# An FP4 quantiser's last subtraction on GpSimd instead of VectorE

### Which function is being tuned?

```python
def fp4_quant_dequant(x):                       # blocks of 16 along the last dimension
    xb = x.reshape(shape[:-1] + (shape[-1] // 16, 16))
    scale = jnp.maximum(jnp.max(jnp.abs(xb), axis=-1, keepdims=True) / 6.0, 1e-12)
    xn = xb / scale
    idx = jnp.searchsorted(_MID, jnp.abs(xn))   # nearest of 0, .5, 1, 1.5, 2, 3, 4, 6
    return (_GRID[idx] * jnp.sign(xn) * scale).reshape(shape)

gate = fp4_linear(x, w_gate)                    # both operands quantised
y = fp4_linear(x, w_up)
return fp4_linear(silu(gate) * y, w_down)       # H = 128, I = 352
```

### What does the change do?

The subtraction of `qm` from the rounded tile is made by GpSimd, just ahead of its product with the scale. VectorE signals `s_round` after the addition, and its part 4 is empty. GpSimd signals a new semaphore, `s_apart`, when it has read `qm`, and VectorE waits for it before it writes `qm` for the next quantisation.

```diff
-        s_round = sem("round")
+        s_round, s_apart = map(sem, ("round", "apart"))
...
                 pool.wait_ge(s_round, n_round[0])
+                link(nc.gpsimd.tensor_tensor(qr[k][:, 0:n], qr[k][:, 0:n], qm[:, 0:n], ALU.subtract))
+                pool.sem_inc(s_apart, 1)
                 nc.gpsimd.tensor_tensor(blocks(src), blocks(qr[k][:, 0:n]), spread_out(bscale[k], n), ALU.mult).then_inc(done, 1)
...
-                if part:
+                if part in (1, 2, 3):
                     dve.wait_ge(s_own["dve"], quant_count[-1])
-                elif k >= 2:
+                elif part == 0 and k >= 2:
                     dve.wait_ge(*quant_ends[k - 2])
+                if part == 2 and k:
+                    dve.wait_ge(s_apart, k)
...
                 elif part == 3:
-                    ins = nc.vector.tensor_tensor(rounded[:, 0:n], qa[:, 0:n], qm[:, 0:n], ALU.add)
+                    nc.vector.tensor_tensor(rounded[:, 0:n], qa[:, 0:n], qm[:, 0:n], ALU.add).then_inc(s_round, 1)
+                    return
                 elif part == 4:
-                    nc.vector.tensor_tensor(rounded[:, 0:n], rounded[:, 0:n], qm[:, 0:n], ALU.subtract).then_inc(s_round, 1)
                     return
```

### What does the profiler show before the change?

How to read it: one execution, slowest core, us unless ns; L and a number is a source line. 1 busy time by engine, 2 the same in 40 slices (tenths; PEclk the granted TensorE clock), 3 DMA queues, 4 the chain that set the end, 5 groups by cost and what they waited for, 6 DMA issues and landing times.

```text
span 489.9 us, 9126 instructions
## 1 busy us (share of the span) xinstructions
PE 436.6 (89%) x3454; PEld 244.7 (50%) x3454; DVE 390.0 (80%) x714; ACT 247.0 (50%) x406; POOL 100.8 (21%) x154
## 2 busy tenths in 40 slices
PE   8988888988899787968979999998669899999996
PEld 7577767575444342432543544563233433324775
DVE  4898989999688999999898888878697777903554
ACT  2610223311655435617536465775337366789883
POOL 4201212111322230400410102442210102212221
PEclk9899999999899999989999999999999999999999
DMA  5300000177038510000002730304830000000001
GB/s 152 98 2 3 1 0 2 36 170 184 1 91 182 118 44 0 2 2 0 2 0 59 168 81 2 82 2 113 191 84 1 2 0 2 1 1 1 23 21 45
DMA packets 30474, 24.14 MB, mean 49 GB/s; under 512 B 4896, under 2 KB 30176, under 8 KB 30432
## 3 DMA queue, kind: packets, MB, share of 16 engines
q1 hardware_dynamic: 29920, 23.50, 19.9%
q10 hardware_dynamic: 512, 0.07, 0.1%
HBM read 6.67 MB, written 4.19 MB: 22 GB/s over the span
## 4 chain that ended last, share of the span: by engine, by line
PE 52%; DVE 30%; ACT 7%; issue 5%; POOL 3%; DMA 1%; ACTq 0%; DVEq 0%; POOLq 0%
PE banks L1114 48%; DVE mx L1032 9%; DVE my L1032 4%; PE banks L1130 3%; ACT probs L766 3%; DVE xn L859 2%; DVE bst L850 2%; POOL rstd L582 2%; POOL probs L638 1%; DVE qr L942 1%; DVE xc L875 1%; DVE qa L936 1%; ACT xs L822 1%; DVE bmax L932 1%; DVE qr L944 1%
## 5 line engine op out<-in xcount | busy, mean ns | idle before, releaser
L766 ACT ACTIVATE probs<-banks 128x1024 f32<-128x1024 f32 (+2 forms) x160 | 143.2, 941 | 72.2 <-PE banks L1114 70.5
L1032 DVE TENSOR_REDUCE mx<-banks 128x2 f32<-128x1024 f32 (+2 forms) x112 | 122.9, 1142 | 21.4 <-PE banks L1114 20.8
L1114 PE MATMUL banks<-Ks,Qs 120*128 120x512 f16 (+3 forms) x384 | 92.8, 332 | 10.1 <-DVE mx L1032 6.6
L1114 PE MATMUL banks<-Qs,Ks 121*128 121x512 f16 (+3 forms) x384 | 82.0, 330 | 5.5 <-DMA Qs<-negm 2.5
L1114 PE MATMUL banks<-probs,vaug 128*32 128x512 f32 (+3 forms) x768 | 80.6, 497 | 6.0 <-POOL probs L638 5.5
L638 POOL TENSOR_SCALAR_AFFINE_SELECT probs<-probs 128x512 f32<-128x512 f32 x64 | 43.5, 683 | 188.8 <-ACT probs L766 188.6
L1114 PEld LDWEIGHTS banks<-Qs,Ks 121*128 121x128 f16 x384 | 29.4, 98 | 72.1 <-issue 20.5
L1114 PEld LDWEIGHTS banks<-Ks,Qs 120*128 120x128 f16 x384 | 36.2, 99 | 48.6 <-DVE mx L1032 15.3
L1032 DVE TENSOR_REDUCE my<-banks 128x2 f32<-128x768 f32 (+3 forms) x48 | 48.0, 1041 | 6.2 <-PE banks L1114 5.9
L1114 PE MATMUL banks<-zerob 128*128 128x128 bf16 x801 | 49.4, 223 | 2.8 <-POOL ident L549 1.8
L1114 PEld LDWEIGHTS banks<-zerob 128*128 128x128 bf16 x801 | 47.9, 100 | 7.5 <-issue 3.8
(11 more groups left out here) (163 smaller groups left out, 598.0 us busy)
## 6 DMA issues: line engine op xcount, KB each, us to landing
Qs<-rsplit SPq DMA_DIRECT2D x48, 128.0 KB
Ks<-rsplit SPq DMA_DIRECT2D x48, 128.0 KB
split_scratch<-split SPq DMA_DIRECT2D x24, 128.0 KB, 2.4
Qs<-split_scratch SPq DMA_DIRECT2D x16, 96.0 KB
Ks<-split_scratch SPq DMA_DIRECT2D x16, 96.0 KB
out_dram<-x SPq DMA_DIRECT2D x4, 256.0 KB, 2.3
x<-L_attn_x_dram SPq DMA_DIRECT2D x2, 256.0 KB, 2.9
cossin<-rotary_dram SPq DMA_DIRECT2D x1, 512.0 KB, 3.2
```

The source lines that it names most:

```text
L766: nc.scalar.activation(probs[k % 2][:, h0:h0 + nh, 0:w], src, ACT.Exp, scale=SCALE).then_inc(s_exp, 1)
L1032: nc.vector.tensor_reduce(dst, src, AX, ALU.max).then_inc(s_mx, 1)
L1114: return nc.tensor.matmul(o, l, r, start=start, stop=stop)
```

### How fast was the old version?

| | |
|---|---|
| median of three runs | 491.07 us |
| the profiled execution: time / span | 491.67 us / 489.9 us |
| TensorE (PE) busy | 436.6 us (89%) |
| VectorE (DVE) busy | 390.0 us (80%) |
| ScalarE (ACT) busy | 247.0 us (50%) |
| GpSimd (POOL) busy | 100.8 us (21%) |
| chain that ended last | PE 52%, DVE 30%, ACT 7%, issue 5%, POOL 3%, DMA 1% |

### Faster or slower?

New time over old: 1.0118, so slower.

The changed kernel takes 496.87 us in the median of six runs (495.88 to 498.86), the kernel before 491.92 us in the runs beside it (489.16 to 493.89). The two medians differ by 4.95 us, 1.0%; the ratio estimated from all the runs is 1.0118, with a 95% interval of 1.0085 to 1.0151. So the kernel became slower by about 5 us, where 1.7 us less had been forecast. The span of the profiled execution is 495.1 us against 489.9.

The account below looks back on a forecast made before the run. The prediction took VectorE to bound about 53 to 110 us and TensorE from about 120 us. Of 2.95 us saved, 1.2 us were lost, leaving 1.7: 491.1 - 1.7 = 489.4 us, range 486.2 to 493.0.

Parts of the forecast that it names:

- four subtractions of 2.95 us: Quantiser, about 53 to 110 us: subtractions of 0.69, 0.57, 0.89 and 0.80 us leave VectorE's chain, 2.95 us together.
- the term for what is lost again: Quantiser: scaled tiles arrive later relative to the rounding, so waiting loses about 1.2 us out of the 2.95 saved.
- 0.85 us of extra time and a 0.06 us wait: Before GpSimd's product: each scaled tile arrives 0.85 us later, plus about 0.06 us for one more wait.
- the shift kept from 120 us on: From about 120 us on: TensorE carries the chain and the shift, 1.7 us, is kept.
- GpSimd's subtraction: Before GpSimd's product: a 128x704 tile estimated at 1.74 us, against 0.89 us on VectorE.
- The single buffer of exponents: Next quantisation: its wait should be free, as over 2 us of other steps come before the buffer is written.
- The strongest way to the other side: Attention: eight subtractions hold up GpSimd's masks, 7 us on top, about 496 us; slower by over 0.5% given 0.16.

### Why was the prediction wrong?

The prediction had three terms: four subtractions of 2.95 us leave VectorE's part of the chain, 1.2 us are lost again because each scaled tile comes later, and the rest, 1.7 us, reaches the end. The kernel became 5 us slower (496.87 against 491.92 us).

**The main cause is GpSimd's new work in front of the products.** With the subtraction made by no engine the kernel took 488.43 us against 492.09 us of the kernel before: the relief is worth 3.7 us. With the subtraction on GpSimd it took 496.87 us, so GpSimd's work takes back 8.4 us. It does so in two ways. With GpSimd busy for about the same time on a tile of 128x4 in place of the subtraction, the kernel took 494.03 us. So 5.6 us of the 8.4 are the latency in front of the product, and 2.8 us are what the wide streams of the real subtraction add.

One trace of each kernel shows the same over the quantiser's stretch, 52 to 197 us of the kernel before. The lag of the changed kernel, that is, how much later the same instruction starts than in the kernel before, grows there by 3.33 us:

- Relief of VectorE: -3.94 us (nobody subtracts).
- Latency: +4.31 us. With the 128x4 tile the lag grew by 0.37 us, and 0.37 + 3.94 = 4.31.
- Wide streams beside VectorE: +2.96 us, the 3.33 of the real subtraction less 0.37.

The last two hold the clock too. In the changed kernel the granted clock was 0.51 and 0.64 at 62 to 66 us, after TensorE had waited 2.5 us for a tile, and its fillers ended 0.75 us after the weight tile was ready (65.61 to 66.36 us). Near 130 us the clock was 0.57 in the changed kernel and 0.50 in the kernel before, and the same 16 matmuls took 4.30 and 4.19 us there. They took 2.80 us with the 128x4 tile, where it was whole. Against that, the kernel with the 128x4 tile alone had a clock of 0.61 and 0.53 at 86 to 90 us, which made VectorE wait about 1.0 us longer for two down products (0.66 and 0.95 us instead of 0.28 and 0.35). With these taken out, an estimate from the figures given here is 4.7 us for latency (4.31 + 1.4 - 1.0) and 1.8 to 2.6 us for the streams.

**The step that failed is the term for what is lost again, 1.2 us.** The runs show 8.4 us in its place (496.87 - 488.43). It was mis-sized, and one of its two parts was missing. The relief was too small by a smaller amount: the chain of the kernel before held a fifth subtraction, of 0.60 us at 54.15 us, that was not counted, and 3.63 us in all.

First, latency. The prediction set 0.85 us of extra time and a 0.06 us wait against each hidden tile, which is what the trace has: from the end of the addition to the start of the product the first hidden tile took 0.99 us before and 1.93 us after. But it took less than half of the relief as lost, and the slower engine's operation was put where little else could run: VectorE, TensorE and ScalarE wait in turn for the tile, the step list has the down product's addition between two parts of the next quantisation, and the input and weight tiles, which it left out, stand in front of the first gate product. TensorE's waits for GpSimd's tiles at 50 to 130 us show it. Before the change, then after it (line waited for: us in total, times, longest us):

```profile
PE banks L1130 <- POOL xn L621: 1.9, 2, 1.3
...
PE banks L1215 <- POOL hprod L621: 0.8, 2, 0.5
PE banks L1196 <- POOL probs L621: 0.7, 1, 0.7
```

```profile
PE banks L1219 <- POOL hprod L623: 3.7, 3, 1.6
PE banks L1134 <- POOL xn L623: 3.5, 2, 2.5
```

These waits are 3.4 us before and 7.2 us after. With the subtraction on GpSimd for the hidden tiles alone, and on VectorE for weights and inputs, the lag grew by only 0.50 us over the stretch and the kernel took 493.41 us against 491.69.

The prediction also had the shift kept from 120 us on, because TensorE carries the chain there. It was not kept: between 235 and 250 us two more subtractions stand on the chain, 1.67 and 1.68 us each, because the later product now comes after TensorE is ready for it. Between 228 and 256 us TensorE waits 1.4 us for hidden products where it waited for none before.

Second, the two engines get in each other's way. The prediction priced GpSimd's subtraction rightly (1.74 us estimated, 1.73 measured) but let it run free of charge beside VectorE. In the changed kernel's timeline (start us, us, engine, line, what):

```profile
75.74 1.68 POOL L621 TENSOR_TENSOR qr<-qr,qm 128x704 f32<-128x704 f32 x1 [6.46 <-DVE qr L946]
76.56 0.89 DVE L936 TENSOR_REDUCE bmax<-hprod 128x44 f32<-128x704 f32 x1
...
77.60 1.39 POOL L623 TENSOR_TENSOR hprod<-qr,bscale 128x704 f32<-128x704 f32 x1 [0.18 <-POOL qr L621]
...
78.17 1.57 DVE L940 TENSOR_TENSOR qa<-hprod,binv 128x704 f32<-128x704 f32 x1
...
83.02 2.12 POOL L621 TENSOR_TENSOR qr<-qr,qm 128x704 f32<-128x704 f32 x1 [4.04 <-DVE qr L946]
83.64 2.05 DVE L877 SCALAR_TENSOR_TENSOR xc<-xs,cw,xc 128x512 f32<-128x512 f32 x1
```

VectorE's product of two SBUF tiles took 1.57 us beside GpSimd's product, 0.89 us without (and 1.54 us with the 128x4 tile, where GpSimd's product is late as well). The convolution's instruction took 2.05 us and the next one 1.87, where 0.75 is the time of one alone, and GpSimd's own subtraction beside it 2.12 instead of 1.68; in the kernel before a single one was stretched, to 1.76 us, by the product. The block maximum, one input and a reduction, took its 0.89 us beside the subtraction.

That is why VectorE lost 3.8 us of busy time and not 11.5. Its busy time is 390.0 us before, 380.9 when nobody subtracts, 381.7 with the 128x4 tile and 386.2 after the change. So 4.5 us of stretching come with the wide subtraction, and 3.2 us stand without it. The Trainium skill, page "SBUF — State Buffer", section "SBUF: two separate sides", says that a GpSimd instruction and a VectorE instruction with two SBUF inputs, or in a mode that uses two ports, want the same pair of ports, and that whichever starts first holds it for the whole instruction; the trace agrees in these rows.

The kernel before, with wide GpSimd subtractions added behind the product, where no one waits for their result, shows the cost by itself: 1.9 us of lag by 88 us, with no operation put in front of any product and the clock whole. It took 494.73 us against 491.69; 0.9 us of these 3.0 us came later, from a mask held up behind the added work.

**The clock was not in the sum.** Both kernels leave TensorE idle for 3.5 us near 217 us, and in both its granted clock falls to half (1.2 GHz). It stayed there until about 221 us before and until 229 us after, and between 197 and 253 us the lag grew by 2.4 us (2.93 to 5.31). With 55 filler matmuls in the idle time of both kernels the clock stayed whole in both, and the lag between the two still grew by 1.2 us (2.08 to 3.26), so the clock made the other 1.2. Fillers took 3.2 us off the changed kernel (496.87 to 493.68 us) and 2.35 us off the kernel before (492.09 to 489.74), so in the medians of several runs this stretch of half clock explains about 1 us of the 5, and 3.9 us (493.68 - 489.74) remain without it. The Trainium skill, page "TensorE: Matmul & The Clock Gate", section "What's actually happening", has the same two clocks and an idle engine falling to the lower; the trace agrees with both.

**What was right.** VectorE bounds the stretch from 52 to 110 us, and its relief pays: 3.7 us when nothing is put in its place. The single buffer of exponents costs nothing (VectorE idled 0.2 us in all before its eight wide exponent instructions, before and after). The strongest way to the other side, subtractions that hold up GpSimd's masks of the probabilities, did not happen: TensorE waits 5.5 us for the masks after as before. That the time given for that case, 496 us, is near the measured one is luck.

Open is how the 8.4 us divide exactly. The medians of several runs give 5.6 and 2.8 us, the traces 4.7 and 1.8 to 2.6 us after an estimate for the clock, both with an uncertainty of one to two us, and what is called latency includes VectorE instructions that newly meet GpSimd's product.

### What carries over to other kernels?

Moving an operation to an idle engine is worth it only if nobody waits for that engine's result: price it as the full time of the slower engine on the path, for every tile, less what the faster one saves, and count also tiles that were off the chain before by less than the added time. Then look at which instructions of the two engines will stand beside each other; in this kernel VectorE and GpSimd instructions on SBUF tiles largely excluded each other, so idle time of one was no room for the other. Before a difference of a per cent is put down to the change, compare the granted clock stretch by stretch: here one idle gap of TensorE that both kernels have cost 1.2 us in one trace and 2.4 in the other, and the same program was 1.9 us later in one trace than in another where a transfer and the clock behind it came out differently. A comparison with the fillers needs them in both kernels: against the unfilled one the whole of a step of 2.4 us looked like the clock's, and half of it was not.

### What was not expected of the hardware?

- Four norm instructions of one SBUF input, 1.11 us together, took 2.80 us beside a GpSimd subtraction and product, and did not merely slow down: the first lasted until the subtraction ended (53.84 us) and the third until the product did (55.11 us).
- A GpSimd operation on a 128x4 tile leaves them alone (1.12 us), though GpSimd is busy for about as long (1.00 and 0.24 us against 1.26).
- GpSimd's subtraction of a 128x704 float32 tile takes 1.73 us, VectorE's 0.89 us. The Trainium skill, page "GPSIMD Engine Reference", in its introduction, calls VectorE roughly twice as fast for elementwise work; the trace agrees (1.9 times).
- The same idle gap of TensorE (3.47 us in both), 3.2 us later in time, was followed by half clock until 229 us instead of 221 us.
